# 16-bit integer writes for ternary weights and rounded activations, and a negated maximum in one pass, in an eight-core transformer kernel

### What is the reference?

```python
# c: ternary feed-forward network
def _act_quant(x):
    scale = 127.0 / jnp.clip(jnp.max(jnp.abs(x), axis=-1, keepdims=True), 0.0001, None)
    y = jnp.clip(jnp.round(x * scale), -128, 127) / scale
    return x + jax.lax.stop_gradient(y - x)

def _ternary_quant(w):
    s = jnp.mean(jnp.abs(w))
    wq = jnp.round(jnp.tanh(w / (s + EPS))) * jnp.arctanh(s)
    return w + jax.lax.stop_gradient(wq - w)
...
# d: latent attention
scores = (jnp.einsum('bhqd,bkhd->bhqk', q_nope, k_nope) + jnp.einsum('bhqr,bkr->bhqk', q_rope, k_rope)) * scale
good = (k_ids <= qs) & (k_ids >= qs - LOOKBACK)
scores = jnp.where(good[:, None, :, :], scores, NEG)
attn = jax.nn.softmax(scores, axis=-1)
...
# f: experts
def weight_quant(w):
    scale = 1.0 / jnp.maximum(jnp.mean(jnp.abs(w)), EPS)
    return jnp.clip(jnp.round(w * scale), -1.0, 1.0) / scale

def activation_quant(x):
    scale = 127.0 / jnp.maximum(jnp.max(jnp.abs(x), axis=-1, keepdims=True), EPS)
    return jnp.clip(jnp.round(x * scale), -128.0, 127.0) / scale

def expert_ffn(x, gw, uw, dw):
    gate = bitlinear(x, gw)
    up = bitlinear(x, uw)
    activated = up * jnp.square(jax.nn.relu(gate))
    return bitlinear(activated, dw)
```

### Which lines change?

A group of weights is now multiplied by the inverse of its size and written as 16-bit integers (which rounds it), and one clip of those integers to -1 and 1 gives the weights as bf16; the inverse is a reciprocal formed when the sizes are. A slot of the ring is free once the integers are written. Phase a rounds one step earlier and all on VectorE, and the two groups of phase e are rounded in the last two steps of phase d. Quantised activations of c and f are written as 16-bit integers by the scaling pass in place of the added constant. Phase d negates the scale and the fill of the masked scores and takes their minimum, which is the negated maximum; the exponential gets scale -1, and the pass that negated the maximum is gone. Buffers named g_int, c_xq, c_hq, f_nxq and f_aq are added as 16-bit integers.

```diff
@@ -218,27 +218,26 @@
     SLOTS = 3
 
 
-    A_MEANS, A_LOADS, A_ROUNDS = {0: 0, 1: 1, 2: 2, 4: 3, 5: 4, 6: 5}, {3: 3, 4: 4, 5: 5, 7: 6}, {3: 0, 4: 1, 5: 2, 7: 3}
-    A_LOWS = {2: 0, 3: 1, 4: 2, 6: 3}
+    A_MEANS, A_LOADS, A_ROUNDS = {0: 0, 1: 1, 2: 2, 4: 3, 5: 4, 6: 5}, {3: 3, 4: 4, 5: 5, 7: 6}, {2: 0, 3: 1, 4: 2, 6: 3}
     B_MEANS, C_MEAN = (6, 7), 8
-    D_MEANS, D_LOADS, D_ROUNDS = {0: 9, 1: 10, 4: 11, 5: 12, 6: 13, 7: 14}, {1: 11, 2: 12, 3: 13, 4: 14}, {0: 8, 1: 9, 2: 10, 4: 11, 5: 12}
+    D_MEANS, D_LOADS, D_ROUNDS = {0: 9, 1: 10, 4: 11, 5: 12, 6: 13, 7: 14}, {1: 11, 2: 12, 3: 13, 4: 14}, {0: 8, 1: 9, 2: 10, 4: 11, 5: 12, 6: 13, 7: 14}
     f_shelf = Shelf(F_AT)
     f_wt = f_shelf.put("f_wt", [P, NW, WE], BF16)
-    f_ws = f_shelf.put("f_ws", [P, 3, NW])
+    f_ws = f_shelf.put("f_ws", [P, 2, NW])
     g_ring = f_shelf.put("g_ring", [P, SLOTS, 2, WE])
-    g_neg = f_shelf.put("g_neg", [P, 2, WE], BF16)
+    g_int = f_shelf.put("g_int", [P, 2, WE], I16)
     g_abs = f_shelf.put("g_abs", [P, 2, WE], BF16)
     g_asum = f_shelf.put("g_asum", [P, 2 * GROUPS])
     g_loaded = [signal(f"g_loaded{k}", 16) for k in range(SLOTS)]
     g_abs_sum, g_mean_psum, g_limits = signal("g_abs_sum", 2), signal("g_mean_psum"), signal("g_limits")
-    g_neg_done, g_wt_ready = signal("g_neg_done"), signal("g_wt_ready")
+    g_size_ready, g_int_ready, g_wt_ready = signal("g_size_ready"), signal("g_int_ready"), signal("g_wt_ready")
 
     def load_group(eng, g):
 
         if g >= GROUPS:
             return
         if g >= SLOTS:
-            eng.wait_ge(g_wt_ready.sem, g_wt_ready.at(g - SLOTS, 1))
+            eng.wait_ge(g_int_ready.sem, g_int_ready.at(g - SLOTS, 1))
         eng.dma_start(g_ring[:, g % SLOTS, :, :].rearrange("p k e -> p (k e)"), d["g_w"][:, g, :])\
             .then_inc(g_loaded[g % SLOTS].sem, 16)
 
@@ -266,54 +265,49 @@
 
         dve.wait_ge(g_mean_psum.sem, g_mean_psum.at(g, 1))
         if g < C_GROUPS:
-            n, col = 1.0 / (HID * FF), slice(g, g + 1)
-            dve.tensor_scalar(c_ws[:, 0, col], mean[:, 0:1], n, None, ALU.mult)
-            dve.tensor_scalar(c_ws[:, 1, col], mean[:, 0:1], 1e-8 / n, ATANH_HALF * n, ALU.add, ALU.mult)
-            ins = dve.tensor_scalar(c_ws[:, 6, col], mean[:, 0:1], 1e-8 / n, -ATANH_HALF * n, ALU.add, ALU.mult)
+            n = 1.0 / (HID * FF)
+            dve.tensor_scalar(c_ws[:, 0, g:g + 1], mean[:, 0:1], n, None, ALU.mult)
+            size, inverse = c_ws[:, 1, g:g + 1], c_ws[:, 6, g:g + 1]
+            ins = dve.tensor_scalar(size, mean[:, 0:1], 1e-8 / n, 2.0 * ATANH_HALF * n, ALU.add, ALU.mult)
         else:
             n, m = 1.0 / (HID * IE), 2 * (g - C_GROUPS)
-            dve.tensor_scalar(f_ws[:, 0, m:m + 2], mean, n, EPS_W, ALU.mult, ALU.max)
-            dve.tensor_scalar(f_ws[:, 1, m:m + 2], mean, 0.5 * n, 0.5 * EPS_W, ALU.mult, ALU.max)
-            ins = dve.tensor_scalar(f_ws[:, 2, m:m + 2], mean, -0.5 * n, -0.5 * EPS_W, ALU.mult, ALU.min)
-        ins.then_inc(g_limits.sem, 1)
-
-    def low_group(dve, g):
-
+            size, inverse = f_ws[:, 0, m:m + 2], f_ws[:, 1, m:m + 2]
+            ins = dve.tensor_scalar(size, mean, n, EPS_W, ALU.mult, ALU.max)
+        ins.then_inc(g_size_ready.sem, 1)
+        dve.wait_ge(g_size_ready.sem, g_size_ready.at(g, 1))
+        dve.reciprocal(inverse, size).then_inc(g_limits.sem, 1)
+
+    def integers(dve, g, k):
+
+        if k == 0:
+            dve.wait_ge(g_limits.sem, g_limits.at(g, 1))
+            if g > 0:
+                dve.wait_ge(g_wt_ready.sem, g_wt_ready.at(g, 0))
         w = g_ring[:, g % SLOTS, :, :]
-        dve.wait_ge(g_limits.sem, g_limits.at(g, 1))
-        if g > 0:
-            dve.wait_ge(g_wt_ready.sem, g_wt_ready.at(g, 0))
-        if g < C_GROUPS:
-            ins = dve.tensor_scalar(g_neg[:, :, :], w, c_ws[:, 6, g:g + 1], None, ALU.is_lt)
-        else:
-            for k in range(2):
-                m = 2 * (g - C_GROUPS) + k
-                ins = dve.tensor_scalar(g_neg[:, k, :], w[:, k, :], f_ws[:, 2, m:m + 1], None, ALU.is_lt)
-        ins.then_inc(g_neg_done.sem, 1)
-
-    def round_half(dve, g, k):
-
-        w = g_ring[:, g % SLOTS, k, :]
-        if g < C_GROUPS:
-            to, limit = c_wt[:, g, k * FF:k * FF + FF], c_ws[:, 1, g:g + 1]
-        else:
+        if g >= C_GROUPS:
             m = 2 * (g - C_GROUPS) + k
-            to, limit = f_wt[:, m, :], f_ws[:, 1, m:m + 1]
-        if k == 0:
-            dve.wait_ge(g_neg_done.sem, g_neg_done.at(g, 1))
-        ins = dve.scalar_tensor_tensor(to, w, limit, g_neg[:, k, :], ALU.is_gt, ALU.subtract)
-        if k == 1:
-            ins.then_inc(g_wt_ready.sem, 1)
+            ins = dve.tensor_scalar(g_int[:, k, :], w[:, k, :], f_ws[:, 1, m:m + 1], None, ALU.mult)
+        elif k == 0:
+            ins = dve.tensor_scalar(g_int[:, :, :], w, c_ws[:, 6, g:g + 1], None, ALU.mult)
+        if k == (1 if g >= C_GROUPS else 0):
+            ins.then_inc(g_int_ready.sem, 1)
+
+    def ternary(dve, g):
+
+        m = 2 * (g - C_GROUPS)
+        to = c_wt[:, g, :].rearrange("p (k e) -> p k e", k=2) if g < C_GROUPS else f_wt[:, m:m + 2, :]
+        dve.wait_ge(g_int_ready.sem, g_int_ready.at(g, 1))
+        dve.tensor_scalar(to, g_int[:, :, :], -1.0, 1.0, ALU.max, ALU.min).then_inc(g_wt_ready.sem, 1)
 
     def round_group(dve, g):
 
-        low_group(dve, g)
         for k in range(2):
-            round_half(dve, g, k)
+            integers(dve, g, k)
+        ternary(dve, g)
 
     def round_pieces(dve, g):
 
-        return (lambda: low_group(dve, g), lambda: round_half(dve, g, 0), lambda: round_half(dve, g, 1))
+        return (lambda: integers(dve, g, 0), lambda: integers(dve, g, 1), lambda: ternary(dve, g))
 
     def keep_clock(pe, to, lhsT, rhs, products):
 
@@ -464,8 +458,6 @@
                     eng.wait_ge(rope_done.sem, rope_done.at(NT, 0))
                 copies(b + 1, 1 - j)
                 shares(b - 1, 1 - j)
-                if b in A_LOWS:
-                    low_group(eng, A_LOWS[b])
 
             copies(0, 0, True)
             copies(1, 1, True)
@@ -711,11 +703,12 @@
                 if scores:
                     sub(b, j)
                 if b in A_ROUNDS:
-                    round_half(dve, A_ROUNDS[b], 0)
+                    for k in range(2):
+                        integers(dve, A_ROUNDS[b], k)
                 if scores:
                     turn_out(b, 0, at < 1)
                 if b in A_ROUNDS:
-                    round_half(dve, A_ROUNDS[b], 1)
+                    ternary(dve, A_ROUNDS[b])
 
             for b in range(3):
                 step(b, b % 2)
@@ -1371,13 +1366,13 @@
                 link.link(dve, dve.tensor_scalar(am[j][:, :], am[j][:, :], 1e-4, 1.0 / 127.0, ALU.max, ALU.mult))
                 link.link(dve, dve.reciprocal(sq[:, :], am[j][:, :]))
                 for k in range(2):
-                    ins = dve.tensor_scalar(xg[:, k, :], xg[:, k, :], sq[:, k:k + 1], MAGIC, ALU.mult, ALU.add)
+                    ins = dve.tensor_scalar(xq[:, k, :], xg[:, k, :], sq[:, k:k + 1], None, ALU.mult)
                 link.link(dve, ins)
                 if not (t < 2):
                     coefficients(j)
                 if not (t == 0):
                     dve.wait_ge(nxT_psum.sem, nxT_psum.at(t - 1, 1))
-                dve.tensor_scalar(nx[:, :, :], xg[:, :, :], MAGIC, 127.0, ALU.subtract, ALU.min)\
+                dve.tensor_scalar(nx[:, :, :], xq[:, :, :], 127.0, None, ALU.min)\
                     .then_inc(nx_ready.sem, 1)
                 link.end()
 
@@ -1434,10 +1429,10 @@
                 tlink.link(dve, dve.reciprocal(hm[:, 6:7], hm[:, 5:6]))
                 tlink.link(dve, dve.tensor_scalar(hm[:, 6:7], hm[:, 6:7], hm[:, 2:3], 127.0, ALU.mult, ALU.mult))
                 dve.tensor_scalar(out_scale[:, t:t + 1], hm[:, 5:6], ws[:, 7, 2:3], 1.0 / 127.0, ALU.mult, ALU.mult)
-                tlink.link(dve, dve.tensor_scalar(flat, flat, hm[:, 6:7], MAGIC, ALU.mult, ALU.add))
+                tlink.link(dve, dve.tensor_scalar(hq[:, :], flat, hm[:, 6:7], None, ALU.mult))
                 if not (t == 0):
                     dve.wait_ge(nhT_psum.sem, nhT_psum.at(t - 1, 1))
-                dve.tensor_scalar(nh[:, :], flat, MAGIC, 127.0, ALU.subtract, ALU.min).then_inc(nh_ready.sem, 1)
+                dve.tensor_scalar(nh[:, :], hq[:, :], 127.0, None, ALU.min).then_inc(nh_ready.sem, 1)
                 tlink.end()
 
             def body(t, j, before=True, ahead=3):
@@ -1759,14 +1751,14 @@
             def step(b, s, tile, pair):
                 j, first = s % 2, b < 2
                 for u in range(2):
-                    act.wait_ge(max_ready.sem, max_ready.at(b, u + 1))
+                    act.wait_ge(masked.sem, masked.at(b, 2 * u + 2))
                     if u == 0 and not first:
                         act.wait_ge(t_psum.sem, t_psum.at(b - 1, 0))
                         act.wait_ge(last_p_in.sem, last_p_in.at(b - 1, 0))
```

(50 more changed lines are left out.)

### What did one profiled run look like?

One profiled execution on the slowest core, in us unless ns is written; L12 is line 12 of the kernel. 1 busy time (PEld: TensorE's weight loads), 2 busy tenths in 40 slices (PEclk: granted clock), 3 DMA queues, 4 the chain that ended last, 5 costly groups with the idle time before them and its releaser, 6 DMA issues.

```text
span 391.2 us, 6219 instructions; the slowest of 8 cores (384.4 to 391.2 us)
## 1 busy us (share of the span) xinstructions
PE 291.9 (75%) x2045; PEld 208.5 (53%) x2045; DVE 277.1 (71%) x707; ACT 213.5 (55%) x531; POOL 113.9 (29%) x142
## 2 busy tenths in 40 slices
PE   1888999888966766975676687879768786748644
PEld 0776776656643543834374466557556663224333
DVE  1346688989793768779466999596307997596983
ACT  2118776577841144375133555796853761478971
POOL 1101281872621010121242444321104850441200
PEclk9989999999996686599566879699898979888986
DMA  7995111443020799330220044440000000000000
GB/s 156 278 222 193 32 29 30 138 139 112 6 74 35 230 284 276 109 110 0 100 55 16 13 134 134 137 135 2 0 2 0 13 16 4 1 0 2 1 13 13
DMA packets 21282, 31.73 MB, mean 81 GB/s; under 512 B 13506, under 2 KB 14980, under 8 KB 19204
## 3 DMA queue, kind: packets, MB, share of 16 engines
q1 hardware_dynamic: 19524, 18.77, 18.3%
q10 hardware_dynamic: 1728, 12.58, 9.8%
HBM read 30.52 MB, written 0.26 MB: 79 GB/s over the span
## 4 chain that ended last, share of the span: by engine, by line
DVE 35%; PE 33%; issue 11%; ACT 11%; DMA 6%; POOL 2%; ACTq 1%; SPq 0%; DVEq 0%; POOLq 0%
DMA g_ring<-in_g_w 4%; DVE f_wt L304 3%; PE ps L769 3%; PE ps L788 3%; DVE d_qs L1832 2%; PE ps L838 2%; DVE a_nm L644 2%; PE ps L819 2%; DMA a_wqk<-in_a_wqk 2%; PE ps L804 2%; PE ps L874 2%; PE ps L2006 2%; PE ps L2863 2%; ACT g_abs L251 2%; DVE d_st L1866 2%
## 5 line engine op out<-in xcount | busy, mean ns | idle before, releaser
L523 ACT ACTIVATE a_pr<-ps,a_nm 128x257 f32<-128x257 f32 x64 | 29.8, 477 | 14.3 <-DVE a_nm L644 14.3
L251 ACT ACTIVATE g_abs<-g_ring 128x1024 bf16<-128x1024 f32 x30 | 31.3, 1050 | 5.2 <-DVE c_wt L304 3.5
L304 DVE SCALAR_TENSOR_TENSOR f_wt<-g_ring,f_ws,g_neg 128x1024 bf16<-128x1024 f32 x24 | 31.0, 1311 | 0.3
L1768 ACT ACTIVATE d_pr<-d_st,d_nm 128x257 f32<-128x257 f32 x32 | 16.0, 502 | 25.5 <-DVE d_nm L1870 25.5
L1984 PE MATMUL ps<-d_kc,d_qc 128*128 128x257 f32 x64 | 21.9, 474 | 4.5 <-POOL d_qc L1687 3.3
L157 POOL TENSOR_TENSOR rstd_all<-std_all,neg_half 128x2 f32<-128x2 f32 x6 | 4.3, 718 | 71.8 <-DVE std_all L150 71.8
L2863 PE MATMUL ps<-f_wt,f_nxT 128*128 128x512 bf16 x64 | 19.0, 435 | 6.7 <-DVE f_act L2753 4.9
L644 DVE TENSOR_REDUCE a_nm<-ps 128x2 f32<-128x514 f32 x32 | 21.8, 682 | 0.0
L838 PE MATMUL ps<-ident,a_pr 128*128 128x128 f32 x128 | 19.9, 279 | 0.5 <-DVE a_pT L652 0.5
L652 DVE COPY a_pT<-ps 128x512 f32<-128x512 f32 x24 | 16.3, 686 | 5.2 <-PE ps L838 5.2
L287 POOL TENSOR_SCALAR g_neg<-g_ring,c_ws 128x2048 bf16<-128x2048 f32 x3 | 16.3, 5442 | 9.4 <-DVE c_wt L304 9.4
(11 more groups left out here) (359 smaller groups left out, 841.1 us busy)
## 6 DMA issues: line engine op xcount, KB each, us to landing
g_ring<-in_g_w ACTq DMA_DIRECT2D x12, 1024.0 KB, 5.3
g_ring<-in_g_w SPq DMA_DIRECT2D x3, 1024.0 KB, 5.1
a_cT<-in_ctx SPq DMA_DIRECT2D x8, 257.0 KB, 4.4
d_cT<-in_ctx SPq DMA_DIRECT2D x8, 257.0 KB, 3.9
d_wo<-in_d_wo SPq DMA_DIRECT2D x1, 2048.0 KB, 14.9
a_wqk<-in_a_wqk SPq DMA_DIRECT2D x2, 512.0 KB, 7.8
d_wuq<-in_d_wuq SPq DMA_DIRECT2D x1, 768.0 KB, 5.5
b_wqk<-in_b_wqk SPq DMA_DIRECT2D x1, 512.0 KB
```

Of the source, the lines that this page charges most:

```text
L251: act.activation(g_abs[:, k, :], g_ring[:, g % SLOTS, k, :], ACT.Abs, accum_out=g_asum[:, 2 * g + k:2 * g + k + 1]).then_inc(g_abs_sum.sem, 1)
L304: ins = dve.scalar_tensor_tensor(to, w, limit, g_neg[:, k, :], ALU.is_gt, ALU.subtract)
L523: ins = act.activation(pr[j][:, g, :], ps[:, S_BANK[u % 2] + k, S:LK], ACT.Exp, bias=nm[j][:, g:g + 1], accum_out=ssum[j][:, 0, g:g + 1])
```

### How fast was the old version?

| What | Before |
|---|---|
| median of 3 runs (lowest to highest) | 397.46 us (394.99 to 399.17) |
| the profiled execution's own time | 393.25 us |
| its span, slowest core (all cores) | 391.2 us (384.4 to 391.2) |
| PE busy | 291.9 us (75%) |
| VectorE busy | 277.1 us (71%) |
| ScalarE busy | 213.5 us (55%) |
| GpSimd busy | 113.9 us (29%) |

### Did it help?

The kernel now needs 3.8% less time.

The changed kernel takes 381.65 us (median of 4 runs, 380.71 to 382.40), beside 396.53 us of the kernel before on the same chips: a ratio of 0.962, with a 95% interval of 0.955 to 0.970. The profiled execution took 382.40 us; its slowest core spans 380.3 us (371.0 to 380.3 over the cores), beside 393.25 and 391.2 us before.

A forecast was written before the change was run, and what follows sets the result against it. VectorE was taken to set the pace for long stretches of the latent attention and the experts. Stage savings summed to 14.5 us, a little of it taken back by other waits, giving 384 us, range 377 to 391 us.

The forecast's parts named there:

- Price of a group: Rounding one group of expert weights on VectorE: 2.2 to 2.9 us after the change, in place of 4.15 us.
- Adapter attention: Adapter attention: rounding a step earlier frees ScalarE's loads and GpSimd's comparisons, saving 2 us.
- Latent attention: Latent attention: five cheaper groups and no negations, less two added groups and ScalarE and TensorE taking over late: 5.5 us saved.
- Later self attention: Later self attention: 1 to 2 us from the chain's comparison and combining plus 3 us for the last group, together 4 us.
- the last group: Last weight group rounded in the later self attention: its removal there was counted as saving 3 us.
- the first group: Later self attention: 5.1 us of comparison and combining leave the chain; part only hides projections, so 1 to 2 us saved.
- Experts and ternary network: Experts: clamps nearly halve and ScalarE's rounding loses its bias tile, 2.5 us; ternary network: narrower last pass, 0.5 us.
- First self attention: First self attention: no gain, because a weight load holds it.

### Why was the prediction right on the time, and where its stages were off?

The forecast was 384 us, 13.5 us below the 397.46 us known then; its stages added up to 14.5 us, of which it left a little to other waits. Measured: 381.65 beside 396.53 us, 14.9 us less.

**The main cause is cheaper rounding of the weights on VectorE.** With the weights' part of the change alone the kernel took 387.27 us beside 395.62 us, 8.4 us less; with all the other parts alone it took 390.1 us, 5.5 us less. Most of the weights' part is the cheaper passes and not the new steps at which they stand: with the groups rounded at their old steps the changed kernel still took 385.95 us (two executions, 383.11 and 388.78 us). VectorE's time was on the path: with the integers kept in 32 bits, so that the clip of 2048 elements took 1.24 in place of 0.70 us and no other pass changed its cost, the kernel took 384.95 us, 3.3 us more than the changed one. The weights' part also frees GpSimd and gives a slot of the ring free before the clip; neither was tried alone.

**Price of a group: right.** I expected 2.2 to 2.9 us in place of 4.15 us, with the lower end if a 16-bit source reads twice as fast. It is 2.22 us. The Trainium skill, "VectorE: DVE Perf Modes", in its section on the perf-mode tier table, gives 693 ns for a single-source pass over 2048 bf16 elements and 1227 ns for fp32. The trace's integer sources of the same widths come close, with 704 ns from int16 and 1237 ns from int32.

**Adapter attention: the term was mis-sized.** I put 2 us on rounding one step earlier, which frees ScalarE's loads and GpSimd's comparisons; the phase fell from 103.6 to 99.2 us, 4.4 us. I had left out VectorE's own passes: its four groups there fell from 10.6 to 8.0 us, although it took over the comparisons from GpSimd. With the groups rounded at their old steps, and all else as in the changed kernel, the phase was 100.6 us: 3.0 us come without the earlier steps and 1.4 us with them. The 32-bit clips alone brought 3.2 us back, more than the 2.1 us that four of them add; the rest of that is not explained.

**Latent attention: 5.5 us expected, 3.8 us measured (103.8 to 100.0 us).** The step that failed is the path: I let the first steps follow VectorE until ScalarE and TensorE take over late, and had no term for a transfer. ScalarE's exponentials did wait less for VectorE, 12.7 in place of 25.5 us on the slowest cores, but then 9.1 us for four 0.5 KB copies, out of the tile that they write next, that landed late beside a 1 MB weight load. With the last four loads cut to 1/32 these waits were gone and the phase took 94.9 us, 8.9 us less than before. So the work removed was worth more than I had counted, and the loads took 5.1 us of it back. The same cut in the kernel before changed nothing (396.75 beside 396.49 us). The negation and other non-weight parts alone gave 2.5 us here. The Trainium skill, "DMA: Bandwidth & Descriptors", in its section on issuing engines not being separate DMA queues, says that transfers started by different engines run on the same 16 DMA engines and interleave. By that rule a copy from SyncE's queue and a load from ScalarE's meet; the runs are in line with it, as the last of four copies took 6.28 us beside such a load and no exponential waited for a copy once the loads were 32 KB.

**Later self attention: 4 us expected, 1.3 us measured (36.0 to 34.7 us).** The step that failed is the last group, which I counted as 3 us, nearly all of it visible. It was not: the stretch that held it fell from 6.89 to 6.56 us in the median of the cores, as VectorE now waits there for TensorE, and the kernel's rounding had filled that wait. For the first group, 5.1 us of work in the chain that ended last, I had counted 1 to 2 us. Its stretch fell from 5.41 to between 3.3 and 3.6 us on four cores and to between 4.9 and 5.0 us on the other four. On those four TensorE's projections took 3.5 to 3.7 us in place of 2.05 us; on one of them the granted clock in that stretch was 0.51, nearly all at the lower level (1.2 GHz), and on one of the fast ones 1.00 (2.4 GHz). Being in the chain that ended last did not make that work the only limit: the projections beside it were almost as long. With the two groups put back there, at the new price, the phase was 0.6 us longer.

**Experts and ternary network: about right.** I expected 2.5 and 0.5 us; the phases fell by 2.9 and 0.9 us, and by 2.8 and 0.7 us without the weights' part. The experts' clamp fell from 0.688 to 0.422 us and ScalarE's rounding from 0.800 to 0.709 us.

**First self attention: no change expected, 1.4 us longer (29.1 to 30.5 us).** I took it to be held by a weight load. On the slowest core of either kernel the chain does run through a 1 MB load, but it took 15.6 us in the changed kernel and 15.7 us before, so it does not make the difference. The granted clock goes with it: six cores of the changed kernel took 30.3 to 31.3 us, and in the last third of the phase their clock was 0.50 (1.2 GHz) throughout; the other two took 28.8 us and had 1.00 (2.4 GHz) in the last sixth. In the sixth before it TensorE was busy for 3.7 of 4.8 us on one of those two, and for 3.2 of 5.2 us on one of the six. Why the clock stayed low on six was not tried, and in four of the six other kernels the phase was 28.9 to 29.2 us.

That the total came out so near is luck in part. The adapter attention gave 2.4 us more than expected, the later self attention 2.7 us less, the latent attention 1.7 us less, the first self attention 1.4 us less, and the experts and the ternary network 0.4 us more each. That leaves 11.9 us of the 14.5. The medians of all runs are 14.9 us apart and the two profiled executions, in which the phases were taken, 10.85 us (393.25 and 382.40 us); that of the kernel before was 3.3 us quicker than its median.

### What carries over to other kernels?

Where a value becomes a small integer anyway, let the pass that scales it write 16 bits: the write costs nothing extra, and the next single-source pass on VectorE took 704 ns in place of 1237 ns for 2048 elements. When an engine that paces a stage gets faster, look in the trace for tiny transfers whose landing it waits for next and for large loads issued beside them; here they took back 5.1 us of 8.9. Price work that stands in the chain by the next-longest path beside it, not by its own duration. Before a difference of one or two microseconds in a phase is put down to the change, compare the granted clock of its stretches core by core: the same products took 2.05 us on some cores of one execution and 3.5 to 3.7 us on others.

### What did the runs show of the hardware that was not expected?

Multiplying float32 and writing 1024 elements took VectorE 757 ns to int16 and 757 ns to int32, and the comparison that wrote bf16 took 763 ns: the width written did not matter. Reading did: 704 ns from int16 and 1237 ns from int32 for 2048 elements, a factor of 1.76.

ScalarE's scaled copy of 512 elements to int16 took 709 ns, and the same with a bias tile and float32 output 800 ns. Float32 rows of other phases point to the bias tile as the cause: out of PSUM, copies of 512 elements without a scale or bias tile took 584 to 628 ns, and an activation with a scale tile 680 ns. The two differences were not separated in a run.

The last of four 0.5 KB copies took 5.05 to 6.28 us to land, twice on each of eight cores, when a 1 MB load was issued beside them. With loads of 32 KB in place of 1 MB no exponential waited for them.

Sixteen float32 products of 128 columns took 2.05 us at a granted clock of 1.00 and 3.68 us at 0.51, in the same phase of one execution on two cores. VectorE's rounding had covered the slower case on all eight cores of the kernel before.
